# Two queues for the first tiles, 64-output matmuls in the top network, and row sums on ScalarE in a factorization kernel

### Which function is being tuned?

```python
e = jnp.stack([tbl_0[ids[:, 0]], ..., tbl_31[ids[:, 31]]], axis=1)     # 1024 x 32 x 16
x0 = xk = e
for W in (W0, W1, W2):                                                   # 32 x h x 64, h = 32, 64, 64
    xk = relu(einsum('bmd,bhd,mhk->bkd', x0, xk, W))                     # 1024 x 64 x 16
    outs.append(sum(xk, axis=2))                                         # 1024 x 64
h = concatenate([concatenate(outs, axis=1), dense_ctx], axis=1)          # 1024 x 208
h = maximum(h @ W_top1 + b_top1, 0.0)                                    # 512
h = maximum(h @ W_top2 + b_top2, 0.0)                                    # 256
y = h @ W_top3                                                           # 1024 x 1
```

### Which lines change?

Five things change together.

- In step 0, tiles 4 to 7 and 12 to 15 are loaded by ScalarE's DMA queue, the others by SyncE's as before. The places at which SyncE stores the next step's rows and loads its pair tile (`AHEAD`) move: in step 0 the store goes from before tile 8 to before tile 4, in step 1 from before tile 6 to before tile 8, and in steps 2 and 3 behind the last tile.
- In steps 3, 4 and 5 GpSimd has two tiles of layer 1 instead of three, and VectorE one more; the gathers between them are dealt out anew.
- VectorE's sums of layers 0 and 1 become accumulating copies on ScalarE, one for each pair of rows, out of the `relu` tile; layer 1 of the last step stays on VectorE.
- Each matmul of the top network with 128 outputs becomes two with 64 outputs, one for each half of the PSUM partitions. The last layer takes 64 rows of `h2` as weights and the one column of `wt3` as the moving side, so that its outputs stand on partitions instead of in one row; each 128 outputs are then copied and stored by themselves.
- Semaphores follow: `act_summed` and `last_summed` in place of `summed`, and `y_ready` for the outputs.

```diff
-POOL_OF = {0: (0, 0), 1: (0, 0), 2: (0, 0), STEPS - 2: (5, 4), STEPS - 1: (5, 4)}
+POOL_OF = {0: (0, 0), 1: (0, 0), 2: (0, 0), 3: (2, 3), 4: (2, 3), 5: (2, 3), STEPS - 2: (5, 4), STEPS - 1: (5, 4)}
 POOL_COUNT = [POOL_OF.get(s, (3, 3)) for s in range(STEPS)]
-POOL_BEFORE = {0: [], 3: [2, 3, 5], 4: [2, 3, 4, 5], 5: [2, 3, 4, 5, 5]}
-GATHERS_AFTER = {1: [1, 1, 8], 2: [1, 1, 4]}
+POOL_BEFORE = {0: [], 2: [5, 6], 3: [2, 3, 5], 4: [2, 3, 4, 5], 5: [2, 3, 4, 5, 5]}
+
+GATHERS_AFTER = {1: [1, 1, 8], 2: [1, 1, 4], (3, 1): [0, 5], (3, 2): [1, 1, 9], (4, 1): [0, 6], (4, 2): [1, 1, 8],
+                 (5, 1): [0, 6], (5, 2): [1, 1, 8]}
 GATHERED_FIRST = 5
-AHEAD = {0: (8, 12), 1: (6, 8), 2: (8, 12), 3: (8, 12)}
+AHEAD = {0: (4, 12), 1: (8, 10)}
+
+BY_SCALAR = [range(4, 8), range(12, 16)]
...
+        def load_tile(queue, s, j):
+            rows = x0_rows[SHIFT[j]:SHIFT[j] + FIELDS, columns(s)].unsqueeze(1).to_broadcast([FIELDS, QUART, width(s)])
+            queue.dma_start(x0bc[:, slot(s, j), 0:width(s)], rows).then_inc(bc_in[s % 2][j // GROUP], 16)
...
+                    if s == 0 and any(j in tiles for tiles in BY_SCALAR):
+                        continue
                     k = TILES * s + j
                     if k >= SLOTS:
                         wait_free(k - SLOTS)
-                    rows = x0_rows[SHIFT[j]:SHIFT[j] + FIELDS, columns(s)].unsqueeze(1).to_broadcast(
-                        [FIELDS, QUART, width(s)])
-                    sp.dma_start(x0bc[:, slot(s, j), 0:width(s)], rows).then_inc(bc_in[s % 2][j // GROUP], 16)
+                    load_tile(sp, s, j)
...
-            def sums(s, l):
-                if l == 2:
-                    dve.wait_ge(relu_done[2], summed2_after(LAST))
-                else:
-                    dve.wait_ge(relu_done[l], s + 1)
-                dve.tensor_reduce(z[:, l, FIRST_ROW[s] // 2:FIRST_ROW[s + 1] // 2],
-                                  relu[:, l, 0:half(s)].rearrange("p (b d) -> p b d", d=DIM), AX_X,
-                                  ALU.add).then_inc(summed[l], 1)
+            def last_sums(l):
+
+                dve.wait_ge(relu_done[l], summed2_after(LAST) if l == 2 else STEPS)
+                dve.tensor_reduce(z[:, l, FIRST_ROW[LAST] // 2:],
+                                  relu[:, l, 0:half(LAST)].rearrange("p (b d) -> p b d", d=DIM), AX_X,
+                                  ALU.add).then_inc(last_summed[l - 1], 1)
...
-                sums(s, 0)
                 layer(s, 2, x2_ps)
-                sums(s, 1)
-            sums(LAST, 2)
+            last_sums(1)
+            last_sums(2)
...
+                if outputs_before(s - 1) > 0:
+                    act.wait_ge(y_ready, outputs_before(s - 1))
...
-                    act.wait_ge(summed[l], s)
+                    act.wait_ge(act_summed[l], FIRST_ROW[s] // 2)
...
+            def sums(s, l):
+
+                act.wait_ge(relu_done[l], s + 1)
+                if l == 1 or s > 0:
+                    act.wait_ge(act_summed[1 - l], FIRST_ROW[s + l] // 2)
+                for b in range(ROWS_OF[s] // 2):
+                    cols, at = slice(DIM * b, DIM * (b + 1)), FIRST_ROW[s] // 2 + b
+                    act.activation(spare[:, cols], relu[:, l, cols], ACT.Copy,
+                                   accum_out=z[:, l, at:at + 1]).then_inc(act_summed[l], 1)
...
-                act.activation(y_sb[:, 0:n], ps, ACT.Copy).then_inc(mlp_act, 1)
-                act.wait_ge(mlp_act, PIECES_OF_CHUNK * (c + 1))
-                act.dma_start(out[first:first + n, :].rearrange("b o -> o b"), y_sb[:, 0:n]).then_inc(stored, 16)
+                    act.wait_ge(stored, 16 * sum(map(columns_out, range(c))))
+                for col in range(columns_out(c)):
+                    rows = min(P, n - P * col)
+                    act.activation(y_sb[0:rows, col:col + 1], ps[0:rows, col:col + 1], ACT.Copy).then_inc(y_ready, 1)
+                act.wait_ge(y_ready, sum(map(columns_out, range(c + 1))))
+                for col in range(columns_out(c)):
+                    rows = min(P, n - P * col)
+                    act.dma_start(out[first + P * col:first + P * col + rows, :], y_sb[0:rows, col:col + 1]
+                                  ).then_inc(stored, 16)
...
+            act.wait_ge(scratch_out[0], 32)
+            for j in BY_SCALAR[0]:
+                load_tile(act, 0, j)
             place_x0g(0)
             square(0)
+            for j in BY_SCALAR[1]:
+                load_tile(act, 0, j)
             finish(0, 0, x1_ps, x1_sb)
+            sums(0, 0)
...
-                if s == LAST:
+                if s < LAST:
+                    sums(s, 1)
+                    sums(s + 1, 0)
+                else:
...
+            def by_halves(ps, w, moving, first, final):
+
+                for h in range(2):
+                    made = pe.matmul(ps[MAPS * h:MAPS * (h + 1)], w[:, MAPS * h:MAPS * (h + 1)], moving, start=first,
+                                     stop=final)
+                return made
...
+            def third(c, ps):
+
+                for b in range(0, CHUNK_ROWS[c], MAPS):
+                    half_of = slice(b % P, b % P + MAPS)
+                    for k in range(H2_TILES):
+                        made = pe.matmul(ps[half_of, b // P:b // P + 1], h2[:, k, b:b + MAPS], wt3_sb[:, k:k + 1],
+                                         start=k == 0, stop=k == H2_TILES - 1)
+                return made
...
-                        ps = x0g_ps[:, piece, CHUNK_B * j:CHUNK_B * j + n]
-                        out_f = slice(P * (2 * piece + j), P * (2 * piece + j + 1))
-                        pe.matmul(ps, wt1a_sb[:, out_f], zt_a[:, 0:n], start=True, stop=False)
-                        made = pe.matmul(ps, wt1b_sb[:, out_f], zt_b[:, first:first + n], start=False, stop=True)
+                        ps, at = x0g_ps[:, piece, CHUNK_B * j:CHUNK_B * j + n], P * (2 * piece + j)
+                        by_halves(ps, wt1a_sb[:, at:at + P], zt_a[:, 0:n], True, False)
+                        made = by_halves(ps, wt1b_sb[:, at:at + P], zt_b[:, first:first + n], False, True)
                 elif piece in (SECOND_A, SECOND_B):
                     j = piece - SECOND_A
                     pe.wait_ge(mlp_act, PIECES_OF_CHUNK * c + H1_TILES)
                     for k in range(H1_TILES):
-                        made = pe.matmul(x0g_ps[:, j, 0:n], wt2_sb[:, k, P * j:P * (j + 1)],
-                                         h1[:, k, 0:n], start=k == 0, stop=k == H1_TILES - 1)
+                        made = by_halves(x0g_ps[:, j, 0:n], wt2_sb[:, k, P * j:P * (j + 1)], h1[:, k, 0:n], k == 0,
+                                         k == H1_TILES - 1)
                 else:
                     pe.wait_ge(mlp_act, PIECES_OF_CHUNK * c + H1_TILES + H2_TILES)
-                    for k in range(H2_TILES):
-                        made = pe.matmul(x0g_ps[0:1, 1, 0:n], wt3_sb[:, k:k + 1], h2[:, k, 0:n], start=k == 0,
-                                         stop=k == H2_TILES - 1)
+                    made = third(c, x0g_ps[:, 1, :])
...
```

More of the change, by code:

```diff
@@ L134 @@
 SIGNALS_OF_CHUNK = 5
-PIECES_OF_CHUNK = H1_TILES + H2_TILES + 1
+PIECES_OF_CHUNK = H1_TILES + H2_TILES
 def taken_before(s):
-    return sum(2 if piece in (FIRST_A, FIRST_B) else 1 for i in range(s) for _, piece in PIECES.get(i, []))
+    return sum(2 if piece in (FIRST_A, FIRST_B) else 1 for i in range(s) for _, piece in PIECES.get(i, [])
+               if piece != THIRD)
 def summed2_after(s):
@@ L150, in copies_after, with columns_out, outputs_before @@
     return 4 * sum(1 for i in range(s + 1) if pool_tiles(i, l + 1))
+def columns_out(c):
+    return -(-CHUNK_ROWS[c] // P)
+def outputs_before(s):
+    return sum(columns_out(c) for i in range(s) for c, piece in PIECES.get(i, []) if piece == THIRD)
 def slot(s, j):
@@ L184, in cin_tower_kernel @@
         relu = sb("relu", [P, 3, HALF])
+        spare = sb("spare", [P, HALF])
         z = sb("z", [P, 3, BATCH // 2])
@@ L192, in cin_tower_kernel @@
         h2 = sb("h2", [P, H2_TILES, CHUNK_B])
-        y_sb = sb("y_sb", [1, CHUNK_B])
+        y_sb = sb("y_sb", [P, CHUNK_B // P])
         wt3_sb = sb("wt3_sb", [P, HID2 // P])
@@ L227, in cin_tower_kernel @@
         relu_done = [sem(f"relu{l}_done") for l in range(3)]
-        summed = [sem(f"summed{l}") for l in range(3)]
+        act_summed = [sem(f"act_summed{l}") for l in range(2)]
+        last_summed = [sem(f"last_summed{l}") for l in (1, 2)]
         zt_ready = sem("zt_ready")
@@ L232, in cin_tower_kernel @@
         mlp_act = sem("mlp_act")
+        y_ready = sem("y_ready")
         stored = sem("stored")
@@ L296, in _, with gathers_after @@
                         sp.dma_start(dst, src).then_inc(mlp_in, 16)
-            sp.wait_ge(stored, 16 * len(CHUNKS))
+            sp.wait_ge(stored, 16 * sum(map(columns_out, range(len(CHUNKS)))))
         @block.gpsimd
         def _(pool):
+            def gathers_after(s, l):
```

(60 more changed lines are left out.)

### What does the profiler show before the change?

The page is one execution under the profiler, slowest core; times in us unless marked ns, Lnnn a source line. Parts: engine busy times, 40 slices in busy tenths (PEclk is TensorE's granted clock), DMA queues, the critical chain, the costliest instruction groups (busy, mean ns, idle before and its releaser), DMA issues.

```text
span 663.4 us, 8542 instructions
## 1 busy us (share of the span) xinstructions
PE 572.4 (86%) x2844; PEld 215.7 (33%) x2844; DVE 557.0 (84%) x367; ACT 309.1 (47%) x1373; POOL 474.0 (71%) x358
## 2 busy tenths in 40 slices
PE   0110588799999999999999999999999999999997
PEld 0110463332233233333333333333333333334344
DVE  0010589999999999999999999899999999999580
ACT  0010133635545475464646563736445755456442
POOL 6776000289888888888888879897989798867450
PEclk9999989999999999999999999999999999999997
DMA  3521179986877778686868585768686878777000
GB/s 113 143 68 22 32 238 358 325 292 251 297 257 282 277 256 299 237 299 217 308 215 311 215 307 202 293 238 294 236 300 255 294 257 298 261 265 286 2 1 0
DMA packets 58198, 150.93 MB, mean 227 GB/s; under 512 B 10822, under 2 KB 22730, under 8 KB 58154
## 3 DMA queue, kind: packets, MB, share of 16 engines
q1 hardware_dynamic: 49952, 148.27, 62.0%
q0 software_dynamic: 8192, 2.11, 2.5%
q10 hardware_dynamic: 10, 0.00, 0.0%
HBM read 147.20 MB, written 3.15 MB: 227 GB/s over the span
## 4 chain that ended last, share of the span: by engine, by line
PE 30%; DVE 27%; DMA 19%; issue 13%; POOL 4%; another core or an unknown queue 4%; SPq 3%; ACT 1%; DVEq 0%
PE y_ps L537 27%; DVE prod L355 25%; DMA x0bc<-x_rows 15%; POOL emb L309 3%; DMA emb<-table,row_sb 2%; SPq L282 2%; DVE z L383 2%; POOL pool_prod L324 2%; DMA x_rows<-emb 1%; PE x0g_ps L598 1%; PE x0g_ps L621 1%; SPq L246 1%; SPq L257 0%; PE x0g_ps L603 0%
## 5 line engine op out<-in xcount | busy, mean ns | idle before, releaser
L355 DVE TENSOR_TENSOR prod<-x0bc,x_ps 128x2048 f32<-128x2048 f32 (+3 forms) x290 | 466.2, 1677 | 61.7 <-issue 26.4
L537 PE MATMUL y_ps<-prod,w_sb 128*64 128x512 f32 (+2 forms) x1920 | 392.9, 545 | 59.0 <-issue 29.7
L324 POOL TENSOR_TENSOR pool_prod<-x0bc,x_sb 128x1024 f32<-128x1024 f32 x96 | 228.2, 2382 | 103.1 <-DMA x0bc<-x_rows 64.6
L309 POOL DMA_INDIRECT emb<-table,row_sb x256 | 244.9, 957 | 66.3 <-issue 64.1
L537 PEld LDWEIGHTS y_ps<-prod,w_sb 128*64 128x64 f32 x1920 | 133.7, 141 | 294.6 <-issue 233.8
L437 ACT ACTIVATE x_ps<-y_ps 64x512 f32<-64x512 f32 (+2 forms) x144 | 75.3, 523 | 159.8 <-PE y_ps L537 96.1
L444 ACT ACTIVATE relu<-y_ps 128x16 f32<-128x16 f32 x480 | 79.2, 289 | 106.8 <-PE y_ps L537 69.4
L537 PE MATMUL y_ps<-pool_prod,w_sb 128*64 128x512 f32 x384 | 98.9, 595 | 3.9 <-POOL pool_prod L324 3.8
L355 DVE TENSOR_TENSOR prod<-x0bc,x0g_ps 128x2048 f32<-128x2048 f32 (+2 forms) x36 | 73.5, 2048 | 19.7 <-issue 11.8
L444 ACT ACTIVATION_READ_ACCUMULATOR relu<-y_ps 128x1 f32 x480 | 79.4, 316 | 0.0
L454 ACT ACTIVATE x_sb<-relu 64x512 f32<-64x512 f32 x120 | 75.4, 629 | 3.1
(11 more groups left out here) (34 smaller groups left out, 75.7 us busy)
## 6 DMA issues: line engine op xcount, KB each, us to landing
x0bc<-x_rows SPq DMA_DIRECT2D x240, 512.0 KB
x0g<-x_rows SPq DMA_DIRECT2D x15, 512.0 KB
emb<-table,row_sb POOLq DMA_INDIRECT x256
x0bc<-x_rows SPq DMA_DIRECT2D x32, 128.0 KB
x0bc<-x_rows SPq DMA_DIRECT2D x16, 256.0 KB
x_rows<-emb SPq DMA_DIRECT2D x15, 128.0 KB
w_sb<-w SPq DMA_DIRECT2D x2, 512.0 KB
x_rows<-emb SPq DMA_DIRECT2D x16, 64.0 KB
```

Of the source, the lines that this page charges most:

```text
L309: pool.indirect_dma_start(emb[:, turn, DIM * n:DIM * (n + 1)], None, table, bass.IndirectOffsetOnAxis(row_sb[:, at:at + 1], 0)).then_inc(g ...
L324: pool.tensor_tensor(pool_prod[:, n % POOL_RING, 0:width(s)], x0bc[:, slot(s, j), 0:width(s)], x[:, 0:width(s)], ALU.mult).then_inc(pool_p ...
L355: made = dve.tensor_tensor(out, left, right, ALU.mult)
L537: made = pe.matmul(ps[MAPS * h:MAPS * (h + 1), 0:half(s)], w, moving[:, half(s) * h:half(s) * (h + 1)], start=first, stop=final)
```

### How long did it take before?

| | before |
|---|---|
| median of three runs | 666.17 us (664.51 to 666.86) |
| profiled execution: its own time, span | 665.23 us, 663.4 us |
| granted clock of TensorE, mean | 0.992 |
| busy: PE, DVE, ACT, POOL | 572.4, 557.0, 309.1, 474.0 us |
| L383, the row sums on VectorE | 37 times, 23.0 us busy |
| L444, accumulating copies on ScalarE | 480 times, 79.2 us busy |
| L309, gathers on GpSimd | 256 times, 244.9 us busy |
| data moved | 150.93 MB, 227 GB/s over the span |

### Did it help?

The edit cost 10.4% of the run time.

The kernel became slower: 740.69 us median (730.38 to 746.11, ten runs) against 665.76 us (664.0 to 671.21, ten runs of the kernel before), a ratio of 1.1042 with a 95% interval of 1.099 to 1.1094. So 70 us were added; 22 us less had been forecast.

The account below looks back on a forecast made before the run. The prediction took VectorE, GpSimd and TensorE as nearly full in the steady stretch, with ScalarE having room. It took 10 us (steady steps) and 12 us (start) from 666 us: 644 us, range 632 to 660.

Parts of the forecast that it names:

- 10 us in the steady steps: Steady stretch, 180 to 600 us: sums off VectorE could give 17 us, GpSimd allows at most 13; 10 counted.
- 12 us at the start: Step 0's later tiles: second queue and earlier issue recover most of the chain's 18.44 us queue wait; 12 us counted.
- 10.5 us of copies on top of 18.6 us fit into a step of 33.3: ScalarE, each steady step: 64 more accumulating copies make 29.1 of 33.3 us, which fits, though late outputs may cost a little.
- The price of one copy: ScalarE's new accumulating copies: each priced like the existing ones, 31.3/190 = 0.165 us.
- a rate, 97% full: GpSimd in the steady stretch: 193.5 of 200 us taken, work unchanged after step 5, so at most 3.2%, 13 us, gained.
- matmuls of the top network: Split top network on TensorE: about neutral, twice as many records of half the cost, 0.24 us against 0.22 us each.
- VectorE's gain: Row sums taken off VectorE, 8.2 us of 200: could give it 4.1%, 17 us over the 420 us from 180 to 600.
- The strongest way to the other side: ScalarE copies at 0.296 us: 37.5 us a step, 4.2 too much over 15 steps, about 715 us; slower given 0.08.

### Why was the prediction wrong?

The forecast was 644 us, from 10 us in the steady steps and 12 us at the start; measured were 735.76 us, by the runs that the ratio compares, against 665.76.

**Main cause: the 64 new copies need 13 us a step in ScalarE's order ahead of the next pair tile, and in the tightest steps, with gaps on top, that is more than there is.** With the sums put back on VectorE and all else kept the changed kernel took 695.3 us: the copies cost 40 of the 70 us. The step of the prediction that failed is "10.5 us of copies on top of 18.6 us fit into a step of 33.3". It is the sum of an average step, and three things were wrong in it:

- The room. An ordinary step of the kernel before (read from 398 to 420 us) has 10.95 us of idle time between ScalarE's layer-0 outputs and the next pair tile, and 3.41 us behind the pair tile, by which it may be late: 14.4 us. In the two middle steps in which an output of the top network stands ahead of the copies, 10.2 and 9.6 us are left behind that output. In the changed kernel these are the two steps in which TensorE waited 11.9 and 12.2 us for the squares of the pair tile. Plain copies of 10.2 us a step at the same place cost nothing (693.2 against 695.3 us), of 13.0 us they cost 29 (724.6). Of 19.1 us that the profiled execution with the 13.0 us lost between the pair tiles of steps 4 and 17, 17.5 fell in those two steps, and 1.6 in eight ordinary ones.
- The gaps. Runs of short instructions on ScalarE show gaps of up to 1.9 us that nothing shown ends, and the sum had no term for them. In each of the two steps with an output, copies of 13 us go some 2 us over the free time of the run without copies, and gaps of 5 to 7 us come on top.
- The price of one copy: 0.20 us and not 0.165, so 12.9 us a step and not 10.5. The old copies read PSUM, the new ones SBUF. The Trainium skill, page "VectorE: DVE Perf Modes", section "The TRN2 errata — SBUF-src ops pay a fixed extra latency per instruction", gives ScalarE 224 cycles beside the elements from SBUF and 172 from PSUM; at its 1.2 GHz the difference is an estimate of 0.04 us. The trace agrees: 0.20 against 0.165 us.

**How the excess travels.** In the first of the two steps with an output VectorE waited 14.11 us for the pair tile and TensorE 11.88 us for the squares of it, which it contracts first in the stage. The next outputs are late by as much, GpSimd gets its copies late (104.3 us of waiting in the whole run, 27.9 before), its gathers end late, and with them the store and the loads of a later step. This chain follows the order of the program; how much of the loss came by it is not shown. The prediction took GpSimd for a rate, 97% full; it is also a link of a loop through ScalarE. A smaller price comes on top: behind the 11.88 us the granted clock of TensorE was 0.50 for 4 us, which is its level of 1.2 GHz, as its rows show:

```profile
416.00:428.00 12.00, 0.41 (x2) 0.32 (x4) 1.49 (x1) 7.11 (x36) 3.94 (x5) 0.64 0.63 237
428.00:432.00 4.00, 4.00 (x12) 1.09 (x10) 4.00 (x3) 3.85 (x7) 0.00 (x0) 0.50 0.00 0
```

The columns are the busy time of PE, PEld, DVE, ACT and POOL, then the clock, the DMA share and GB/s. In the next 4 us the clock was 0.89.

**What of the 40 us is not the time.** Copies of the same time in 28 instructions a step cost 29 us, the 64 accumulating ones 40. The other 11 us go with the short instructions: in the first three steady steps the accumulating copies lost 14.8 us and the long ones 0.1. The changed kernel shows 36 us of idle time that nothing ended ahead of accumulating copies and reads, the kernel with 28 long copies 14 us ahead of its copies and its layer-2 sums. What makes the gaps is not shown, and so it is open why copies of 13.0 us bring them and most steps have none. The new stores of the outputs come ahead of them in the two steps above, but no run has the copies together with the old stores.

**The stores and the shares, 28 us that the prediction had at 0.** It priced the matmuls of the top network (neutral, and they were: 1.73 us for 1.92) and not the stores. A chunk's output now leaves as 4-byte pieces, one for each row, and gathers behind it landed late: the store of step 11 came 4.8 us behind the last gather's issue, where it had been 1.3. With the last layer and its output as one row again, the sums being on VectorE, the time fell from 695.3 to 678.6 us and the wait was 1.4 us. The Trainium skill, page "DMA: Bandwidth & Descriptors", section "Specifications", says that transfers under 512 B are read, changed and written back; whether that is what held the gathers no run here shows. The other part is the order of gathers and stores in steps 2 to 5, of which the prediction said nothing: the store of step 3 moved from 89.35 to 99.30 us, and eight or nine gathers instead of four came behind the last product. With the old order, the sums being on VectorE, the time was 678.5 us. The two gains of 17 us overlap; no run has both parts put back.

**The start gave nothing.** The prediction counted 12 of 18.44 us, since the later tiles of step 0 had a queue of their own. The wait was 18.36 us. All sixteen tiles of step 0 had been issued by 21.5 us, where the last four had been issued from 27.7 us on before, and the wait ended at 70.3 us, where it had ended at 67.5. So their issue was not what ended it; what did is open, and was not tried.

**VectorE's gain.** The sums did leave VectorE, but it was busy for 128.85 of 150 us, where it had been 147.67, and the rest went in waits. What their leaving is worth by itself no run shows: with half of them on ScalarE, where they cost nothing, the time was 690.6 against 695.3 us, and the intervals overlap. The strongest way to the other side had been put as copies of 0.296 us, 4.2 us too much in each of 15 steps, and 715 us. It was the right engine, with the wrong step: the copies were cheaper than that, the loss fell unevenly on the steps, and 28 us came from elsewhere. That its number lies nearer than the forecast is partly luck.

### What carries over to other kernels?

Before work is moved to an engine that looks half idle, mark in its own order where the idle time stands and what waits for the instruction behind it: only the gap at that place is free, and the time by which what follows may be late. Do it for the step with the least room and not for the average one, since a few tight steps can carry the loss. Price the moved instruction by its own source and size, start to start, and not by a similar one. Where a loop of gather, store, load and compute sets the step, look for what lands just behind each small store or moved wait, however little it moves.

### What did the runs show of the hardware?

- An accumulating copy of 16 columns took 0.20 us out of SBUF and 0.165 us out of PSUM, start to start, its read of the sum included; a plain copy of 440 columns took 0.465 us. One long reduction on VectorE did 32 such sums in 0.68 us.
- Runs of such short copies show gaps of up to 1.9 us that nothing in the trace ends, 36 us in all in the changed kernel.
- Two stores of 128 pieces of 4 bytes moved next to no data and took 0.87 us to issue, but gathers of another queue right behind them landed some 3.5 us later; with the output as one row, the store behind the same gathers waited 1.4 us and not 4.8.
